# The second normalised rows turned by pairs of token tiles, with fewer unread products around them

### What does this kernel compute?

```python
xn = _layernorm(x, axis=-1)
x = x + _L0_attn_ref(xn, W_qkv) + _L0_ffn_ref(xn, w_gate, w_up, w_down)   # fp4-quantised ffn
xn = _layernorm(x, axis=-1)            # "second normalised rows"
x = x + _L1_attn_ref(xn, Wq, Wk, Wv) + _L1_ffn_ref(xn, Wq, routers, leaf_values, Wout_w, Wout_b)
# _L1_attn: q, k, v = xn @ W.T; rope on q and k; softmax attention in 16 heads of 16 channels
# _L1_ffn:  gate = sigmoid(xn @ Wq.T @ routers.T); leaf products; @ leaf_values; @ Wout.T + b
```

### What does the change do?

`xn1T` i now turns both channel halves of token tiles 2i and 2i+1, instead of channel half i of all four tiles. So `xn1T` 0 waits for two tiles' `ln1_apply`, and `xn1T` 1 for four. The copies out are as large as before and write a 2 x 256 view; `gate` i and `V1` i wait for `xn1T` i; `QK` still waits for both. The unread products become two, placed before `xn1T` 1, and two before `QK` 0. Several places in the tables are set anew, none of them by more than a few positions.

```diff
@@ DENSE (moved entries)
-    -8: [("ln0_stats", 0)], -3: [("ln0_apply", 0), ("load", 0)],
+    -8: [("ln0_stats", 0)], -5: [("load", 0)], -3: [("ln0_apply", 0)],
...
-    5: [("q0", 1), ("v0", 1)], 7: [("S0", 0)], 9: [("S0", 1)], 10: [("S0", 2)], 11: [("PT", 0), ("S0", 3)],
+    5: [("q0", 1), ("v0", 1)], 7: [("S0", 0)], 8: [("S0", 1)], 9: [("S0", 2)], 11: [("PT", 0), ("S0", 3)],
...
-    47: [("xn1T", 1), ("bias", 0), ("QK", 0), ("QK", 1)], 49: [("gate", 0)], 53: [("gate", 1)],
+    47: [("xn1T", 1), ("QK", 0), ("bias", 0), ("QK", 1)], 48: [("gate", 0)], 53: [("gate", 1), ("rope_q", 0)],
...
-    55: [("V1", 0), ("leaf", 6)], 56: [("rope_k", 0), ("rope_q", 0), ("rope_k", 1), ("leafT", 0)], 58: [("leafT", 1)],
-    59: [("out", 0), ("part0", 1), ("out", 1), ("part1", 0)], 60: [("V1", 1)], 61: [("part1", 1)],
+    55: [("V1", 0), ("leaf", 6), ("rope_k", 0)], 56: [("rope_k", 1), ("leafT", 0)], 58: [("leafT", 1)],
+    59: [("out", 0), ("part0", 1), ("part1", 0), ("out", 1)], 60: [("V1", 1), ("part1", 1)],
@@ LATER: scalar gains ("leafT", 0): 3 and ("xn1T", 0): 1; vector ("hT", 3): 6 -> 9, gains ("h_magic", 1): 1,
@@ loses ("h_scale", 3): 1; gpsimd ("bias", 0): 5 -> 4
-OFF_STACK = (2, 7, 16, 35)
-OFF_SPLIT = (29, 53, 65, 80)
+OFF_STACK = (3, 10, 20, 36)
+OFF_SPLIT = (31, 53, 65, 79)
...
-OFF_STORE = 93
+OFF_STORE = 85
-MAX_LAST = (3, 8, 13, 21, 24, 25, 31, 33, 36, 37, 41, 44, 45, 46, 47, 49, 51, 53, 56, 58, 60, 63)
+MAX_LAST = (1, 8, 11, 21, 23, 24, 25, 31, 33, 37, 39, 41, 44, 45, 46, 49, 51, 53, 55, 56, 58, 60, 63)
+CLOCK_ROWS, CLOCK_PARTS = 2, 2
@@ TensorE
-                    if (step, i) == ("xn1T", 0):
-                        keep_clock(o, 5)
+                    if (step, i) == ("xn1T", 1):
+                        keep_clock(o, CLOCK_ROWS)
...
-                        wait_for(pe, ln_done[1], b, T, T)
+                        wait_for(pe, ln_done[1], b, T, 2 * i + 2)
...
-                    for t in range(T):
-                        last = nc.tensor.transpose(o[:, t * P:(t + 1) * P], src[:, t, i * P:(i + 1) * P], ident[:, :])
+                    for k in range(T):
+                        t, c = (2 * i + k % 2, k // 2) if step == "xn1T" else (k, i)
+                        last = nc.tensor.transpose(o[:, k * P:(k + 1) * P], src[:, t, c * P:(c + 1) * P], ident[:, :])
...
-                    if i == 0:
+                    if step == "V1":
+                        done(b, src, i)
+                    elif i == 0:
...
-                        keep_clock(o, 4)
+                        keep_clock(o, CLOCK_PARTS)
...
                 elif step == "gate":
                     o = into(b, step, i)
+                    done(b, "xn1T", i)
@@ ScalarE (VectorE's low part likewise, into xnT[:, 1, :, half])
+                elif step == "xn1T":
+                    o = take(b, step, i)
+                    nc.scalar.activation(xnT[:, 0, :, 2 * i * P:2 * (i + 1) * P], o.rearrange("p (c n) -> p c n", c=CB), ACT.Copy)\
+                        .then_inc(act_read[BANK[step, i]], 1)
```

More of the change, by code:

```diff
@@ L76 @@
 LATER = {
[2 rows of a table removed]
+    "scalar": {("PT", 3): 2, ("QK", 3): 1, ("S0", 0): 1, ("S0", 2): 1, ("V1", 1): 3, ("g", 2): 2, ("leafT", 0): 3,
+        ("leafT", 1): 1, ("ln1_apply", 0): 7, ("ln1_apply", 1): 4, ("ln1_apply", 2): 3, ("part0", 0): 2,
+        ("v0", 0): 2, ("xn1T", 0): 1},
     "vector": {("D", 1): 1, ("D", 2): 3, ("PV0", 0): 2, ("PV0", 1): 1, ("PV0", 2): 2, ("PV0", 3): 1, ("S0", 0): 1,
[1 row of a table removed]
-        ("h_scale", 3): 1, ("leaf", 3): 1, ("leaf", 4): 1, ("leaf", 5): 1, ("ln0_apply", 0): 4, ("ln1_apply", 1): 8,
+        ("g", 2): 1, ("g", 5): 2, ("g", 6): 1, ("hT", 2): 2, ("hT", 3): 9, ("h_magic", 1): 1, ("h_magic", 2): 3,
+        ("h_scale", 1): 1, ("leaf", 3): 1, ("leaf", 4): 1, ("leaf", 5): 1, ("ln0_apply", 0): 4, ("ln1_apply", 1): 8,
         ("ln1_apply", 2): 4, ("ln1_stats", 2): 2, ("out", 0): 1, ("out", 1): 3, ("q0", 0): 1, ("qx_magic", 0): 4,
         ("qx_scale", 0): 3, ("u", 2): 2, ("xn1T", 0): 1},
-    "gpsimd": {("bias", 0): 5, ("h_magic", 0): 3, ("h_magic", 1): 1, ("h_magic", 2): 5, ("h_magic", 3): 1,
+    "gpsimd": {("bias", 0): 4, ("h_magic", 0): 3, ("h_magic", 1): 1, ("h_magic", 2): 5, ("h_magic", 3): 1,
         ("h_scale", 0): 2, ("h_scale", 1): 2, ("h_scale", 3): 3, ("ln0_stats", 0): 1, ("ln1_stats", 1): 3,
@@ L994, in dense @@
                     ln_apply(b, 1, i)
-                elif step in ("xnT", "xn1T"):
+                elif step == "xnT":
                     hi_of(b, step, i, xnT[:, 0, i, :], SEQ)
+                elif step == "xn1T":
+                    o = take(b, step, i)
+                    nc.scalar.activation(xnT[:, 0, :, 2 * i * P:2 * (i + 1) * P], o.rearrange("p (c n) -> p c n", c=CB), ACT.Copy)\
+                        .then_inc(act_read[BANK[step, i]], 1)
                 elif step == "v0":
@@ L1185, in dense @@
                     quantize_magic(qxv, qxc, qx, lambda n: wait_for(dve, qx[n], b, 1, 1))
-                elif step in ("xnT", "xn1T"):
+                elif step == "xnT":
                     lo_of(b, step, i, lambda f: xnT[:, f, i, :], SEQ)
+                elif step == "xn1T":
+                    o = take(b, step, i)
+                    half = slice(2 * i * P, 2 * (i + 1) * P)
+                    nc.vector.tensor_tensor(xnT[:, 1, :, half], o.rearrange("p (c n) -> p c n", c=CB),
+                                            xnT[:, 0, :, half].bitcast(F32), ALU.subtract).then_inc(read[BANK[step, i]], 1)
                 elif step in ("q0", "xqT"):
```

### Where does the old version spend its time?

The page is one execution under the profiler, slowest core; times in us unless marked ns, Lnnn a source line. Parts: engine busy times, 40 slices in busy tenths (PEclk is TensorE's granted clock), DMA queues, the critical chain, the costliest instruction groups (busy, mean ns, idle before and its releaser), DMA issues.

```text
span 2030.2 us, 32312 instructions
## 1 busy us (share of the span) xinstructions
PE 1891.0 (93%) x11186; PEld 1251.1 (62%) x11186; DVE 1418.2 (70%) x2458; ACT 1063.1 (52%) x1661; POOL 961.6 (47%) x1054
## 2 busy tenths in 40 slices
PE   4969899999999999999999999999999999999997
PEld 3857566665656667565666756666665666656532
DVE  9546676777667777666776767677776767776674
ACT  2332454646555564645655455564655546465566
POOL 4454445454453544536355443635535454544551
PEclk7989999999999999999999999999999999999999
DMA  3001001101010010101101010110101011010110
GB/s 118 1 11 42 33 32 36 38 30 40 32 51 33 31 40 31 39 33 43 38 22 50 31 43 33 39 38 26 46 30 48 32 35 39 29 41 31 42 55 32
DMA packets 60049, 75.71 MB, mean 37 GB/s; under 512 B 14065, under 2 KB 34544, under 8 KB 59888
## 3 DMA queue, kind: packets, MB, share of 16 engines
q1 hardware_dynamic: 58096, 71.55, 10.2%
q10 hardware_dynamic: 768, 1.05, 0.2%
q0 software_dynamic: 1024, 1.05, 0.2%
HBM read 13.83 MB, written 8.39 MB: 11 GB/s over the span
## 4 chain that ended last, share of the span: by engine, by line
PE 71%; DVE 8%; ACT 4%; issue 3%; POOL 1%; SPq 1%; ACTq 0%; DMA 0%; POOLq 0%; DVEq 0%
PE dense L367 11%; PE dense L368 9%; PE dense L369 9%; PE max L797 8%; PE pv L827 6%; PE dense L719 5%; DVE negm L1346 5%; PE exp L811 4%; PE dense L744 4%; PE dense L749 4%; PE dense L782 2%; PE dense L737 2%; ACT pe_buf L1066 2%; DVE xnT L1159 2%; PE pv L849 2%
## 5 line engine op out<-in xcount | busy, mean ns | idle before, releaser
L1346 DVE TENSOR_REDUCE negm<-max 128x2 f32<-128x1024 f32 x485 | 592.6, 1222 | 244.5 <-PE max L797 242.4
L1066 ACT ACTIVATE pe_buf<-exp 128x1024 f32<-128x1024 f32 x477 | 489.6, 1026 | 412.1 <-PE exp L811 402.1
L797 PE MATMUL max<-KS,QS 48*128 48x512 f32 x970 | 233.8, 478 | 28.8 <-DVE negm L1346 21.8
L827 PE MATMUL pv<-pe_buf,V 128*17 128x512 f32 x1952 | 256.8, 598 | 0.9 <-ACT pe_buf L1066 0.8
L811 PE MATMUL exp<-QS,KS 50*128 50x512 f32 x954 | 205.8, 426 | 7.6 <-ACT pe_buf L1066 7.6
L1403 POOL TENSOR_TENSOR hv<-hv,rcp 128x704 f32<-128x704 f32 x64 | 88.9, 1389 | 257.3 <-DVE rcp L1136 257.3
L797 PEld LDWEIGHTS max<-KS,QS 48*128 48x128 f32 x970 | 91.2, 184 | 175.6 <-issue 80.7
L367 PE MATMUL dense<-Wgu,qT 128*128 128x352 f32 x512 | 182.2, 356 | 1.1 <-DVE x L1199 1.1
L1407 POOL TENSOR_TENSOR hv<-hv,hc 128x704 f32<-128x704 f32 (+1 forms) x80 | 131.9, 1648 | 89.0 <-DVE hc L1145 89.0
L369 PE MATMUL dense<-Wgu,qT 128*128 128x352 f32 x512 | 165.2, 323 | 0.0
L368 PE MATMUL dense<-Wgu,qT 128*128 128x352 f32 x512 | 165.1, 323 | 0.0
(11 more groups left out here) (232 smaller groups left out, 4104.1 us busy)
## 6 DMA issues: line engine op xcount, KB each, us to landing
QS<-parts SPq DMA_DIRECT2D x768, 32.0 KB
KS<-parts SPq DMA_DIRECT2D x736, 32.0 KB
x<-in_L_attn_x SPq DMA_DIRECT2D x16, 512.0 KB, 4.0
out<-y SPq DMA_DIRECT2D x16, 512.0 KB, 3.1
QS<-nmT ACTq DMA_DIRECT2D x128, 8.0 KB
KS<-parts POOLq DMA_DIRECT2D x32, 32.0 KB, 2.3
y<-in_L_attn_W_qkv SPq DMA_DIRECT2D x1, 768.0 KB, 7.7
pq<-in_L_ffn_w_down SPq DMA_DIRECT2D x1, 704.0 KB, 8.5
```

What stands on the lines that cost most here:

```text
L797: last = nc.tensor.matmul(pair_bank[:, a, :], QS[r:r + KDATA, j, t * P:(t + 1) * P], KS[r:r + KDATA, j, :], start=True, stop=True)
L827: last = nc.tensor.matmul(into[q:q + D + 1, :], V1[:, par, m, h, :], pe_buf[:, v % NE, :], start=(m == 0), stop=(m == T - 1))
L1066: nc.scalar.activation(pe_buf[:, s:s + 2, :], pair_bank[:, :, :], ACT.Exp, scale=D ** -0.5).then_inc(exp_done, 1)
L1346: nc.vector.tensor_reduce(negm[:, g % 2, t, a:a + 2], pair_bank[:, :, :], AX.X, ALU.max, negate=True)\
```

### How fast was the old version?

| what | value |
|---|---|
| median of three executions | 2031.87 us |
| the profiled execution | 2032.03 us, span 2030.2 us |
| TensorE (matmul) busy | 1891.0 us, 93% |
| VectorE, ScalarE, GpSimd busy | 70%, 52%, 47% |
| TensorE's mean granted clock | 0.986 |
| share of TensorE in the chain that ended last | 71% |
| TensorE's wait for VectorE's xnT (L367 <- L1159), whole span | 24.5 us in 32 waits |
| its wait for VectorE's negm (L797 <- L1346) | 21.8 us in 33 waits |
| its wait for ScalarE's xn (L676 <- L955) | 8.1 us in 16 waits |

### Faster or slower?

The kernel needs nearly the same time, 0.47% less.

The changed kernel takes 2023.38 us (median of six executions, 2022.47 to 2025.14) against 2032.1 us before (six executions beside it): 8.7 us less by the medians, and a ratio of 0.9953 with a 95% interval of 0.9943 to 0.9963. The profiled execution took 2022.47 us, its span is 2020.7 us.

A forecast was written before the change was run, and what follows sets the result against it. TensorE, busy 93% of the span, sets the time, and the chain behind the last tile sets QK's start. QK 0.65 us sooner over 16 batches is 10.4 us, about 2021.5; predicted 2021 us, range 2009 to 2032 us.

The forecast's parts named there:

- QK starts 0.65 us sooner in each batch: Behind the last tile one low part follows instead of two: QK near 1070.4, 0.65 us sooner, 10.4 us over 16 batches.
- The other steps: First pair's copies fit ScalarE's 0.74 us and VectorE's 1.80 us gaps; second pair's high part still starts near 1068.98.
- taking unread products away gains nothing by itself: In TensorE's wait for normalised rows, removing unread products alone gains nothing; the chain behind the last tile sets QK's start.
- the new places were taken at nothing: New table places could win or lose, with TensorE's waits for negm at 21.8 us; the likeliest case counts nothing.
- a fall of the clock was unlikely: At the site idle stretches grow to 0.9 and 1.0 us; clock loss held unlikely, as 0.74 us showed none.
- its rival: Clock halved for some 2 us of work per batch: net 22 us more, 2053 us; slower by over 0.2%: 0.12.

### Why was the prediction right, and where its sum was off?

The forecast was 2021 us, faster, with a range of 2009 to 2032 us. The kernel took 2023.38 us, 8.7 us (0.43%) less than before. The main cause is the one that was forecast: TensorE can start `QK`, the first product that needs all four token tiles, sooner, because only half of the turned rows still has to be copied out behind the last tile. With the turning changed alone, the places in the tables and the number of unread products left as they were, the kernel took 2021.47 us, 9.4 us less than before, and QK started 4.40 us after the last maxima in front of the site, for 5.00 us before.

- **That QK starts 0.65 us sooner in each batch.** Right in its mechanism, 0.60 us measured. The term was one low part (VectorE's subtraction behind ScalarE's rounded copy) priced as half of a run of two, 1.29 / 2. Two low parts in a row overlap a little; one by itself takes 0.69 us, so what falls away is 1.29 - 0.69 = 0.60 us. Sixteen times that is 9.6 us, and the turning alone measured 9.4 us. The other steps held: the first pair's copies fell into gaps of ScalarE and VectorE, and the second pair's high part starts 2.94 us after the maxima, for 2.93 us before.

- **That taking unread products away gains nothing by itself.** Right: with two and two in place of five and four in the kernel before, and nothing else, the ratio was 1.0001 (0.9992 to 1.001). They fill a wait whose end other engines set. In the changed order the same was true of QK's start, but not of the clock, as the last point says.

- **That the new places were taken at nothing.** Too low: with the new places alone the kernel took 2028.65 us, 2.2 us less than before (a ratio of 0.9978 to 0.9996), and each batch was about 0.2 us shorter. Which of the places does it stays open.

- **That a fall of the clock was unlikely, since idle stretches of 0.74 us had cost none.** This step failed, in part. The idle stretches had been estimated at 0.9 and 1.0 us and measured 0.69 and 1.03 us; in the changed kernel three of thirteen batches run QK's first products at 1.2 GHz, which makes those batches 120.7 us long for 119.15 us: 1.6 us each, 4.8 us in the profiled execution. The prediction had named this as its rival, at about 2 us in every batch. What shows the cause is the number of unread products, changed alone in the changed kernel: with five and four the clock never fell and the kernel took 2019.14 us (11.7 us under the kernel before); with two and two it fell in three of thirteen batches, in two traces, and the kernel took 8.3 to 8.7 us less than before; with none it fell in nine of thirteen and the kernel took 2040.28 us, 7.9 us more than before. The medians of five and four and of two and two have intervals that overlap (0.9922 to 0.995 against 0.9943 to 0.9963 and 0.9947 to 0.9975); the traces tell these two apart, and so does the granted clock of whole executions: 0.987 on average over the five with five and four, 0.984 over the eleven with two and two, 0.974 over the five with none.

That the forecast came so near is thus partly luck: it left out two terms of opposite sign, 2 to 3 us gained by the places and some 3 to 5 us lost by the clock. With the turning at 9.4 us, the places at 2.2 and the clock at 4.8, the sum is 6.8 us; 8.7 us was measured, and the ratio's interval alone is 4 us wide.

One thing stays open. In the kernel before, two and two unread products left idle stretches of 1.07 and 1.20 us, longer than the changed kernel's 0.69 and 1.03 us, and all thirteen batches kept the full clock. So the length of a stretch doesn't decide it alone. The two orders differ in where the eight transposes stand in the wait and in the length of a batch; which of these counts was not tried.

The Trainium skill, "TensorE: Matmul & The Clock Gate", section "What's actually happening", says that a gate passes the array's clock at half or at full rate, by how busy the engine has been of late. The steps of 0.43 and 0.23 us between products of 512 columns show the two rates here, and between 240 us and the last 4 us of the span the lower one came, in the changed kernel, only at QK, behind the site's idle stretches.

### What carries over to other kernels?

When several engines stand between the last piece of an input and the first product that needs it all, cut the work by the order in which the input arrives, so that only the last piece's share stays behind it; price that share by an instruction standing alone (0.69 us), not by the mean of a run (1.29 / 2). Products that fill a wait cost nothing as long as another engine ends the wait, and they can hold the clock: when a wait gets shorter, take away only as many as no longer fit, and look at the granted clock of the stretch behind it batch by batch, since the mean over the span of one execution can hide it: it was 0.986 in the profiled executions before and after alike.

### What was not expected of the hardware?

Idle stretches of 0.69 and 1.03 us, broken up by two products of 512 columns and four transposes each, were followed by the lower clock in three batches of thirteen and not in the other ten, although the timeline ahead of QK is the same in all of them to 0.02 us. Behind stretches of 1.07 and 1.20 us in another order of the same work it never came. With four unread products the low stretch covered about eight of QK's twelve products; with none it covered, in five of the nine batches, all twelve.

The batches that lose the clock come at regular distances. Without the first batch, whose QK lies in the opening, they are in the changed kernel the fourth, ninth and fifteenth of the sixteen in one execution and the fourth, tenth and fifteenth in the other; with no unread products two of every three lose it, and every third keeps it. What they are in step with was not tried.
